# Score products of two heads stacked on 64 partitions each, with upper and lower halves alternating

### Which function is being tuned?

```python
def _L0_attn_ref(hidden_states, Wq, Wk, Wv, Wo, gate):          # 16 heads of 16, B, S, H = 4, 256, 256
    q, k, v = hidden_states @ Wq.T, hidden_states @ Wk.T, hidden_states @ Wv.T
    ...
    q = q * cos + rotate_half(q) * sin
    k = k * cos + rotate_half(k) * sin
    q, k, v = (split_heads(q), split_heads(k), split_heads(v))
    k_feat = jax.nn.elu(k) + 1.0
    memory = jnp.einsum('bhsd,bhse->bhde', k_feat, v)
    norm_term = k_feat.sum(axis=2)
    q_feat = jax.nn.elu(q) + 1.0
    mem_out = jnp.einsum('bhsd,bhde->bhse', q_feat, memory)
    denom = jnp.einsum('bhsd,bhd->bhs', q_feat, norm_term)[..., None]
    mem_out = mem_out / denom
    scores = jnp.einsum('bhqd,bhkd->bhqk', q, k) * scale
    attn = jnp.einsum('bhqk,bhkd->bhqd', jax.nn.softmax(scores, axis=-1), v)
    g = jax.nn.sigmoid(gate)
    combined = g * mem_out + (1.0 - g) * attn
    ...
    return combined @ Wo.T

def _L0_ffn_ref(x, W1, W2, W3):                                 # S, D, H = 256, 256, 1024
    hidden = jax.nn.silu(x @ W1.T) * (x @ W3.T)
    hidden = fwht(hidden)                                       # Walsh-Hadamard transform over H
    return hidden @ W2.T

x = L0_attn_hidden_states
x = x + _L0_attn_ref(_layernorm(x, axis=-1), ...)
x = x + _L0_ffn_ref(_layernorm(x, axis=-1), ...)
```

### What was edited?

The stacks now have 8 slots of two heads instead of 16 of one. An even head lies on partitions 0 to 63 and an odd head on 64 to 127; its dimensions are 4 partitions apart with the parts in rows 0, 1 and 2, and the maximum sits in rows 3 and 35 of each half. Score and shifted products contract 64 partitions instead of 128. Where a score product and a shifted product of heads of different halves stand side by side in the order on TensorE, `both` issues their four matmuls alternating; there are 22 such places. Everything that goes by the place of a head (weights' order, cosine tables, mask, transfers, the slot of the row maximum) follows. The loops over single calls are written out, which changes nothing by itself.

```diff
 HH = NH // DC
 STRIP = 32
 VW = HD + 1
-ROW_STEP = 8
-ROW_AT = (0, 4, 5)
-MAXROW = 2
+ROWS = P // 2
+HP = NH // 2
+ROW_STEP = 4
+ROW_AT = (0, 1, 2)
+MAXROW = (3, 35)
 EPS = 1e-5
...
-    inv_freq = inv_freq.reshape(HH, HD).T.reshape(P)
+    inv_freq = inv_freq.reshape(HH // 2, 2, HD).transpose(1, 2, 0).reshape(P)
...
-    c[:, C_MASK:C_MASK + HH] = (i[:, None] % HH == np.arange(HH)[None, :])
+    c[:, C_MASK:C_MASK + HH] = (2 * (i[:, None] % 4) + i[:, None] // ROWS == np.arange(HH)[None, :])
...
-        zeros = sb("zeros", [2, S])
+        zeros = sb("zeros", [4, S])
...
-        q_stack = sb("q_stack", [P, NH, S], F32R)
-        k_stack = sb("k_stack", [P, NH, S], F32R)
+        q_stack = sb("q_stack", [P, HP, S], F32R)
+        k_stack = sb("k_stack", [P, HP, S], F32R)
...
+        def head_rows(h):
+            return slice(ROWS * (h % 2), ROWS * (h % 2) + ROWS)
...
-                    sp.dma_start(q_stack[MAXROW:MAXROW + 2, HH * c:HH * c + HH, :].bitcast(F32),
-                                 zeros[:].unsqueeze(1).broadcast_to([2, HH, S])).then_inc(stack_in[c], 16)
+                    sp.dma_start(q_stack[MAXROW[0]:P:MAXROW[1] - MAXROW[0], HH // 2 * c:HH // 2 * (c + 1), :].bitcast(F32),
+                                 zeros[:].unsqueeze(1).broadcast_to([4, HH // 2, S])).then_inc(stack_in[c], 16)
...
-                        sp.dma_start((q_stack, k_stack)[m][ROW_AT[s]:P:ROW_STEP, HH * c:HH * c + HH, :].bitcast(F32),
+                        sp.dma_start((q_stack, k_stack)[m][ROW_AT[s]:P:ROW_STEP, HH // 2 * c:HH // 2 * (c + 1), :].bitcast(F32),
...
-                half = slice(HH * (g % 2), HH * (g % 2) + HH)
-                sp.dma_start(q_stack[MAXROW + 1:MAXROW + 2, half, :].rearrange("o h (t n) -> o (h t) n", t=TT).bitcast(F32),
+                half = slice(HH // 2 * (g % 2), HH // 2 * (g % 2 + 1))
+                sp.dma_start(q_stack[MAXROW[1]:P:ROWS, half, :].rearrange("o h (t n) -> o (h t) n", t=TT).bitcast(F32),
...
-                dve.tensor_reduce(rowmax[g % 2][:, h, :], score_bank[n % 2][:], AX.X, ALU.max).then_inc(rowmax_s, 1)
+                dve.tensor_reduce(rowmax[g % 2][:, HH // 2 * (h % 2) + h // 2, :], score_bank[n % 2][:], AX.X, ALU.max).then_inc(rowmax_s, 1)
...
-            def score(n):
+            def score_tile(n, tt):
                 b, h = divmod(n, NH)
-                if h % HH == 0:
+                if h % HH == 0 and tt == 0:
                     pe.wait_ge(stack_in[h // HH], stack_count(b))
-                bank = claim(score_bank[n % 2])
-                for tt in range(TT):
-                    mm = pe.matmul(bank[:, tt, :], q_stack[:, h, tt * P:tt * P + P], k_stack[:, h, :],
-                                   start=True, stop=True)
-                mm.then_inc(score_ps, 1)
+                bank = claim(score_bank[n % 2]) if tt == 0 else score_bank[n % 2]
+                mm = pe.matmul(bank[:, tt, :], q_stack[head_rows(h), h // 2, tt * P:tt * P + P], k_stack[head_rows(h), h // 2, :],
+                               start=True, stop=True)
+                if tt == TT - 1:
+                    mm.then_inc(score_ps, 1)
                 free[bank.name] = (rowmax_s, n + 1)
 
             def transpose_max(g):
@@ -1199,16 +1204,29 @@
                 pe.transpose(bank[:, 0, 0:P], rowmax_pad[g % 2][:], ident).then_inc(maxT_ps, 1)
                 free[bank.name] = (nm_lo_s, g + 1)
 
+            def shifted_tile(n, tt):
+                h = n % NH
+                if h % HH == 0 and tt == 0:
+                    pe.wait_ge(maxrow_in, 32 * (n // HH + 1))
+                bank = claim(exp_bank[n % 2]) if tt == 0 else exp_bank[n % 2]
+                mm = pe.matmul(bank[:, tt, :], k_stack[head_rows(h), h // 2, tt * P:tt * P + P], q_stack[head_rows(h), h // 2, :],
+                               start=True, stop=True)
+                if tt == TT - 1:
+                    mm.then_inc(exp_ps, 1)
+                free[bank.name] = (prob_s, n + 1)
+
+            def score(n):
+                for tt in range(TT):
+                    score_tile(n, tt)
+
             def shifted(n):
-                h = n % NH
-                if h % HH == 0:
-                    pe.wait_ge(maxrow_in, 32 * (n // HH + 1))
-                bank = claim(exp_bank[n % 2])
                 for tt in range(TT):
-                    mm = pe.matmul(bank[:, tt, :], k_stack[:, h, tt * P:tt * P + P], q_stack[:, h, :],
-                                   start=True, stop=True)
-                mm.then_inc(exp_ps, 1)
-                free[bank.name] = (prob_s, n + 1)
+                    shifted_tile(n, tt)
+
+            def both(n, m):
+                for tt in range(TT):
+                    score_tile(n, tt)
+                    shifted_tile(m, tt)
 
...
             score(10)
             memory(0)
-            shifted(0)
-            score(11)
+            both(11, 0)
             shifted(1)
             hadamard(3, 1, False)
...
-            score(35)
-            for k in range(24, 26):
-                shifted(k)
-            score(36)
+            both(35, 24)
+            both(36, 25)
             ffn_down(0)
-            score(37)
-            for k in range(26, 28):
-                shifted(k)
-            score(38)
+            both(37, 26)
+            both(38, 27)
             project_qk(3, 3)
-            shifted(28)
-            score(39)
+            both(39, 28)
             shifted(29)
             ffn_down(1)
             shifted(30)
...
-            shifted(38)
+            both(43, 38)
             transpose_rows(5)
-            score(43)
-            shifted(39)
-            score(44)
+            both(44, 39)
             ffn_down(4)
             score(45)
...
-        return np.ascontiguousarray(np.asarray(w).T.reshape(D, DC, HH, HD).transpose(0, 1, 3, 2).reshape(D, D))
+        return np.ascontiguousarray(np.asarray(w).T.reshape(D, DC, HH // 2, 2, HD).transpose(0, 1, 3, 4, 2).reshape(D, D))
```

More of the change, by code:

```diff
@@ L392, in split_max @@
                 act.wait_ge(nm_hi_s, g + 1)
-                half = slice(HH * (g % 2), HH * (g % 2) + HH)
-                act.dma_start(q_stack[MAXROW:MAXROW + 1, half, :].rearrange("o h (t n) -> o (h t) n", t=TT).bitcast(F32),
+                half = slice(HH // 2 * (g % 2), HH // 2 * (g % 2 + 1))
+                act.dma_start(q_stack[MAXROW[0]:P:ROWS, half, :].rearrange("o h (t n) -> o (h t) n", t=TT).bitcast(F32),
                               nmT_hi[:].bitcast(F32)).then_inc(maxrow_in, 16)
@@ L470, in load_first_k @@
                     act.wait_ge(ready, 1)
-                    act.dma_start(k_stack[ROW_AT[s]:P:ROW_STEP, 0:HH, :].bitcast(F32),
+                    act.dma_start(k_stack[ROW_AT[s]:P:ROW_STEP, 0:HH // 2, :].bitcast(F32),
                                   src[:, 0, 1, :].bitcast(F32)).then_inc(stack_in[0], 16)
@@ L1347, in _ @@
             keep_clock(1)
[L1348 to L1354, removed]
+            project_qk(0, 0)
+            project_qk(0, 1)
+            project_qk(0, 2)
+            project_qk(0, 3)
+            project_v(0, 0)
+            project_v(0, 1)
+            hadamard(0, 0, False)
+            hadamard(1, 0, False)
+            hadamard(0, 1, False)
+            hadamard(1, 1, False)
             transpose_rows(1)
@@ L1367, in _ @@
             project_v(1, 1)
-            for k in range(3, 5):
-                score(k)
+            score(3)
+            score(4)
             project_qk(1, 0)
@@ L1372, in _ @@
             project_qk(1, 1)
-            for k in range(6, 8):
-                score(k)
+            score(6)
+            score(7)
             transpose_features(0)
@@ L1394, in _ @@
             shifted(4)
-            for k in range(12, 14):
-                score(k)
+            score(12)
+            score(13)
             shifted(5)
             read_memory(0, 0)
-            for k in range(6, 8):
-                shifted(k)
-            score(14)
+            shifted(6)
+            both(14, 7)
             read_memory(0, 1)
@@ L1409, in _ @@
             project_qk(2, 1)
-            for k in range(16, 18):
-                score(k)
+            score(16)
+            both(17, 8)
             memory(1)
[L1413 to L1416, removed]
+            both(18, 9)
+            both(19, 10)
             project_qk(2, 2)
-            shifted(10)
-            for k in range(20, 22):
-                score(k)
+            score(20)
+            score(21)
             shifted(11)
             project_qk(2, 3)
-            for k in range(12, 14):
-                shifted(k)
-            score(22)
-            for k in range(14, 16):
-                shifted(k)
+            shifted(12)
+            both(22, 13)
+            shifted(14)
+            shifted(15)
             score(23)
@@ L1430, in _ @@
             transpose_max(2)
-            for k in range(0, 2):
-                read_memory(1, k)
+            read_memory(1, 0)
+            read_memory(1, 1)
             project_out(0, 0)
```

(147 more changed lines are left out.)

### What does the profiler show before the change?

How to read it: one execution, slowest core, us unless ns; L and a number is a source line. 1 busy time by engine, 2 the same in 40 slices (tenths; PEclk the granted TensorE clock), 3 DMA queues, 4 the chain that set the end, 5 groups by cost and what they waited for, 6 DMA issues and landing times.

```text
span 186.1 us, 4047 instructions
## 1 busy us (share of the span) xinstructions
PE 176.3 (95%) x1462; PEld 156.9 (84%) x1462; DVE 150.1 (81%) x319; ACT 97.4 (52%) x195; POOL 87.0 (47%) x83
## 2 busy tenths in 40 slices
PE   6995999987999999999999999999999999999993
PEld 3494799965976898799799989979979998999992
DVE  7699789999999999898798889879866389845451
ACT  3541782784386667656275537655443682233260
POOL 8659069991686222951456507142230332413352
PEclk9999699999999999999999999999999999999999
DMA  5997450605105004200600321023000010000001
GB/s 158 323 393 273 117 135 1 173 4 146 32 4 149 27 0 104 79 4 4 170 2 4 100 80 48 12 77 103 0 4 0 4 56 5 0 4 28 30 0 56
DMA packets 12767, 13.53 MB, mean 73 GB/s; under 512 B 1516, under 2 KB 11980, under 8 KB 12748
## 3 DMA queue, kind: packets, MB, share of 16 engines
q1 hardware_dynamic: 11356, 12.10, 21.5%
q10 hardware_dynamic: 1392, 1.19, 2.3%
HBM read 5.71 MB, written 1.05 MB: 36 GB/s over the span
## 4 chain that ended last, share of the span: by engine, by line
PE 77%; SPq 7%; DVE 5%; DMA 5%; issue 3%; ACT 1%; POOL 1%; DVEq 0%; POOLq 0%; ACTq 0%
PE score_bank L1289 10%; PE exp_bank L1208 8%; PE score_bank L1189 8%; PE down_bank L1311 8%; SPq L296 5%; PE pv_bank L1223 5%; PE exp_bank L1289 5%; PE score_bank L1293 5%; DMA k_stack<-part_lo 5%; PE score_bank L1342 4%; PE down_bank L1315 4%; PE pv_bank L1267 3%; PE misc_bank L1255 3%; PE exp_bank L1293 2%; PE misc_bank L1160 2%
## 5 line engine op out<-in xcount | busy, mean ns | idle before, releaser
L690 POOL TENSOR_TENSOR hid_lo<-wide_raw,hid_hi 128x256 fp32r<-128x256 f32 x32 | 23.7, 748 | 59.8 <-ACT hid_hi L435 59.8
L831 DVE TENSOR_REDUCE rowmax_pad<-score_bank 128x2 f32<-128x512 f32 x64 | 42.5, 685 | 7.4 <-PE score_bank L1189 6.7
L405 ACT ACTIVATE prob<-exp_bank 128x512 f32<-128x512 f32 x48 | 27.2, 598 | 9.4 <-PE exp_bank L1208 7.9
L1189 PE MATMUL score_bank<-k_stack,q_stack 128*128 128x256 f32 x128 | 25.5, 293 | 0.6 <-DMA k_stack<-part_lo 0.3
L1208 PE MATMUL exp_bank<-q_stack,k_stack 128*128 128x256 f32 x128 | 25.3, 296 | 0.2 <-ACT prob L405 0.2
L1189 PEld LDWEIGHTS score_bank<-k_stack,q_stack 128*128 128x128 f32 x128 | 19.2, 189 | 2.3 <-DMA k_stack<-part_lo 1.2
L1289 PE MATMUL score_bank<-h2T_hi,w_hi 128*128 128x256 f32 x80 | 21.1, 287 | 0.0
L435 ACT ACTIVATE hid_hi<-wide_raw 128x256 fp32r<-128x256 f32 x32 | 13.0, 414 | 14.4 <-DVE wide_raw L945 7.0
L1289 PE MATMUL score_bank<-h2T_hi,w_lo 128*128 128x256 f32 x80 | 20.5, 279 | 0.0
L1208 PEld LDWEIGHTS exp_bank<-q_stack,k_stack 128*128 128x128 f32 x128 | 19.1, 189 | 1.7 <-issue 0.8
L1311 PE MATMUL down_bank<-w_hi,hid_hi 128*128 128x256 f32 x64 | 17.0, 288 | 0.0
(11 more groups left out here) (147 smaller groups left out, 451.9 us busy)
## 6 DMA issues: line engine op xcount, KB each, us to landing
q_stack<-part_hi SPq DMA_DIRECT2D x16, 128.0 KB
k_stack<-part_hi SPq DMA_DIRECT2D x14, 128.0 KB
xs<-in_x SPq DMA_DIRECT2D x4, 256.0 KB, 3.1
prob<-in_w2T SPq DMA_DIRECT2D x1, 1024.0 KB, 9.3
wide_raw<-in_w1T SPq DMA_DIRECT2D x1, 1024.0 KB, 11.3
wide_raw<-in_w3T SPq DMA_DIRECT2D x1, 1024.0 KB, 12.6
q_stack<-part_lo SPq DMA_DIRECT2D x8, 128.0 KB
out_y<-xs SPq DMA_DIRECT2D x8, 128.0 KB, 1.8
```

The source lines that it names most:

```text
L405: act.activation(prob_of(n), exp_bank[n % 2][:], ACT.Exp, scale=SCALE).then_inc(prob_s, 1)
L690: pool.tensor_tensor(hid_lo[:, n % 3, :], ffn_work[n % 3], hid_hi[:, n % 3, :].bitcast(F32), ALU.subtract).then_inc(hid_lo_s, 1)
L831: dve.tensor_reduce(rowmax[g % 2][:, h, :], score_bank[n % 2][:], AX.X, ALU.max).then_inc(rowmax_s, 1)
L1189: mm = pe.matmul(bank[:, tt, :], q_stack[:, h, tt * P:tt * P + P], k_stack[:, h, :], start=True, stop=True)
```

### How long did it take before?

| | before |
|---|---|
| time, median of 3 | 187.46 us (186.63 to 187.74) |
| profiled execution, its own time | 187.91 us |
| its span | 186.1 us |
| TensorE matmul busy | 176.3 us, 95% |
| TensorE weight loads busy | 156.9 us, 84% |
| VectorE busy | 150.1 us, 81% |
| ScalarE busy | 97.4 us, 52% |
| GpSimd busy | 87.0 us, 47% |
| score matmuls (L1189) | 128, busy 25.5 us, mean 293 ns |
| shifted matmuls (L1208) | 128, busy 25.3 us, mean 296 ns |
| share of TensorE in the chain that ended last | 77% |
| granted TensorE clock, mean | 0.991 |

### Did it help?

The kernel now needs 8.5% more time.

| | before | changed |
|---|---|---|
| time, median | 187.6 us (186.63 to 188.21, 4 runs) | 203.33 us (202.35 to 203.99, 4 runs) |
| ratio | | 1.0846, 95% interval 1.0799 to 1.0892 |
| profiled span | 186.1 us | 202.2 us |
| TensorE matmul busy | 176.3 us, 95% | 191.4 us, 95% |
| weight loads busy | 156.9 us, 84% | 154.2 us, 76% |

The direction was forecast, the size was not: 196 us, with a range that ended at 202 us. The busy times of VectorE and ScalarE are the same within 1 us. TensorE's matmul busy time rose by 15.1 us, which is nearly the whole difference, with the same 1462 matmuls. Its mean granted clock is the same in both profiled executions, 0.991 and 0.992.

What follows compares the result with a forecast made beforehand. The prediction took TensorE to bound the second half, with VectorE almost full from 45 to 60 us. It summed 187.5 + 17 for shape changes - 5 for overlap = 199 us, lowered to 196 us for a cheaper way back; range 183 to 202.

Steps and rivals of the forecast that it cites:

- TensorE bounds the second half, and what is added to it there shows in full: From 135 to 150 us TensorE is busy 15.00 of 15 us, VectorE 8.55; groups behind 75 us are all on the path.
- A change of rows costs what the change to 32-column tiles costs: Assumption that switching to 64 rows loses 0.16 us, like the traced switch to 32-column tiles near 122 us.
- The rival that a change to 64 rows doesn't empty the array: Changing between 128 and 64 rows costs nothing, only overlap counts: about 183.5 us; faster by over 1% was given 0.31.
- 0.16 us for each change: Loss per shape change around 64-row groups: first tiled product counts from 122.64 us, after the full matmul's end, not 0.12 after its start.
- 88 changes: Some 44 groups behind 75 us, two changes each, at 0.16 us: 14 us lost, all on the path.
- The way back may cost less: Returning to full-array matmuls may cost less than 0.16 us, so the forecast was taken as 196 instead of 199 us.
- The 24 early groups of 64-row products lose 3 us beyond the slack: The 24 groups before the 44 behind 75 us lose perhaps 3 us beyond the slack.
- The overlap gives 4 to 5 us: 22 interleaved pairs hiding 0.24 us each, 5.3 us, perhaps 2 more at neighbouring heads; about a third falls where VectorE is full.
- Transfers counted as zero and the order not counted: Stack and maximum transfers keep their bytes and count as zero; the sum has no term for the new order's own cost.

### Why the prediction had the direction right and the size wrong

**The main cause.** The change puts 130 additional changes of the array's shape, between full matmuls of 128 rows and products of 64 rows, into the order on TensorE. Each costs 0.19 to 0.20 us where TensorE is on the chain that ended last, on entering the 64-row shape and on leaving it. With the score and shifted products back at 128 partitions, and layout, transfers and order left as changed, the kernel took 188.99 us (1.2% over the kernel before) instead of 203.33 us (8.5% over). With only the score products on 64 rows, so half as many 64-row matmuls but 22 more changes and little overlap, it took 211.25 us. The chain of the changed kernel at a place with two 64-row products between full matmuls (start us, us, what):

```profile
118.01 0.43 PE score_bank L1193 x2
118.44 0.67 PE down_bank L1329 x4
119.11 0.23 PE down_bank L1333 x2
119.34 0.47 PE exp_bank L1307 x4
```

It counts 0.43 us for two products that need 0.24 us without a change, and 0.67 us for four matmuls that need 0.47. In each case it is the first matmul of the new shape that counts 0.31 us instead of 0.12, close to the 0.28 us that one matmul lasts from its start to its end: it is counted as if it overlapped hardly at all with the one before it. The Trainium skill states this rule in TensorEngine Tiling (Array Packing), Key Properties: a change of tiling mode, not of tile, drains TensorE. The trace agrees, with 0.20 us for each change here.

**Where the 15.8 us lie.** Each part is a difference between the ratios of two runs, times the kernel before, and uncertain by 1.2 to 1.9 us. The full-height kernel (products back at 128 partitions) leaves 2.2 us for order, layout and transfers. The kernel with 64 rows only from score product 32 on took 200.03 us; by it the late part adds 11.3 us and the part before it 2.3 us. The parts add up to 15.8 us by construction; the check is the late part, for which 81 changes at 0.20 us less 42 hidden matmuls at 0.118 us make 11.2 us. Seen the other way, with all 64-row products in the same half, where nothing can overlap, the kernel took 209.65 us: the changes cost 21.0 us, and the overlap of the halves gives 7.4 us back. Over all 130 changes that is 0.16 us each, as part of the early ones is hidden behind other waits.

**TensorE bounds the second half, and what is added to it there shows in full: right.** The late part lost 11.3 us, and its changes and hidden matmuls make 11.2; the difference between the runs is uncertain by 1.9 us.

**A change of rows costs what the change to 32-column tiles costs: right as a mechanism.** The forecast was drawn from the only change of shape in the trace of before, and the way back from it costs 0.18 to 0.20 us there, as with the 64-row products. The rival that a change to 64 rows doesn't empty the array, with 183.5 us, is refuted by the 0.31 and 0.67 us above.

**0.16 us for each change: mis-sized, and read from a row that doesn't show it.** I had taken the end of the last full matmul, where the chain begins to count the first tiled one, less the start that this one would have had without a stall. But every piece of the chain begins where the one before it ends, stall or no stall. Only the length that is counted tells: 0.31 us for the first matmul behind a change in place of 0.12 us, so 0.19 to 0.20 us. What I had computed, the 0.28 us of a matmul less the 0.12 us between two, is the part of the price that a loss of all overlap makes. That the array gives up this overlap is borne out by the 0.31 us; the row itself could not tell it, so the guess was right without support. The rest is perhaps the first weights of the new shape: in the changed kernel they begin to load at 106.80 us, and the matmul in front ends at 106.87; no run took this part by itself, and the ends of matmuls are modelled. The full price stood in the trace of before, on the chain behind the 32-column products:

```profile
108.42 0.65 PE exp_bank L1289 x4
124.51 0.44 PE exp_bank L1208 x2
155.16 0.67 PE score_bank L1289 x4
```

Elsewhere on the chain four full matmuls mostly take 0.47 us, and two take 0.24. For the late part that is 81 x 0.04 = 3.2 us too little; counting 88 changes there instead of 81 made up 1.1 us of it.

**"The way back may cost less", so 196 instead of 199 us: wrong.** It costs 0.20 us as well. These 3 us were taken off for two matmuls that were busy for 0.51 instead of 0.40 us; a busy time of overlapping matmuls doesn't show the distance between them. The chain counts the same two with 0.44 instead of 0.24 us (124.51).

**The 24 early groups of 64-row products lose 3 us beyond the slack: about right in size, not in its reason.** Together with their overlap they lost 2.3 us, where price and count alone make 5.6. The slack was put down to VectorE, which was almost full there. The chain of before, however, waits in this part for transfers of the key stack:

```profile
43.95 3.75 DMA k_stack<-part_lo
59.11 2.45 DMA k_stack<-part_lo
74.07 2.45 DMA k_stack<-part_lo
```

These are 8.7 us, and the issuing of the transfers stands on the chain beside them. In the changed kernel the chain over the first 75 us goes through none of these transfers, and one transfer of the maximum is left there (2.5 us). So the chain left TensorE for these transfers in the early part, and time added on TensorE may first have taken up waiting for them. No run tested this alone.

**The overlap gives 4 to 5 us: too low.** With all 64-row products in one half the kernel took 209.65 us, so the overlap is worth 7.4 us. I counted interleaved pairs, 44 matmuls and some neighbours; between the changes of shape up to 78 can be hidden, as the halves are paired across the order of issue. The interleaving that the change writes out brings nothing: with these products issued one after the other the kernel took 203.05 us.

**Transfers counted as zero and the order not counted: wrong for the order.** The kernel before with only the new order took 189.58 us, 1.5% over the 186.72 us of the kernel before on the same chip. A score matmul now stands between the shifted matmuls and delays the exponential, and shifted products wait 2.1 us for the maximum, for ScalarE and for their bank, instead of 0.2 us. That these waits make up the whole 1.5% is argued, not shown.

**In sum**, the forecast's terms made 199.5 us: late 14 us less 5 us of overlap, early 3 us. Measured were 11.3 us late (2.3 us more), 2.3 us early (0.7 us less) and 2.2 us of order and layout that were not in the sum, which makes 203.3 us. The 3 us taken off for the way back carried the forecast further from it, to 196 us.

### What carries over to other kernels?

Count the changes of the array's shape before counting what tiles can overlap: here each cost 0.20 us, as much as 1.7 matmuls of 256 columns. So a group of 64-row products between full matmuls had to hide four of them to break even (0.40 us over 0.118 us each), and 36 of the 68 groups held only two matmuls in all. The group of eight at 106.87 us took 0.67 us and cost another 0.20 us on the way back, 0.87 us in all; eight products of 128 rows took 0.96 us. By the same estimate row tiles pay where more of them stand together, which no run here tried. Where small products are sprinkled between full ones to fill gaps, a contraction padded with zeros to 128 rows takes the same 0.12 us and keeps the shape. A busy share of 95% can hide such a loss, so compare the distances of the matmuls on the chain, and the number of matmuls in a window, not the busy time.

### What did the hardware show that I had not expected?

The two 64-row halves can start matmuls out of the order of issue. In the kernel that issues the interleaved places one product after the other, with two score matmuls issued ahead of two shifted ones, the first shifted one started at 103.31 us, 0.01 us behind the first score matmul and 0.22 us ahead of the second. The Trainium skill, in TensorE: Matmul & The Clock Gate, section The mechanism, has matmuls start and end strictly in program order; in this trace the starts differ from that across halves, and the measurement decides; on the ends it says nothing, as they are modelled. Their weights load side by side too, as in the changed kernel at 106.80 us (start us, us):

```profile
106.80 0.18 PEld L1193 LDWEIGHTS score_bank<-k_stack,q_stack 64*128 64x128 f32 x1
106.80 0.18 PEld L1212 LDWEIGHTS exp_bank<-q_stack,k_stack 64*128 64x128 f32 x1
```

A product of 64 rows alone is no faster than one of 128: with all of them in one half they follow each other every 0.12 us, as full ones do.
